# Last lane's residual placed in PSUM by VectorE, wider start-up products, and a new order of work, in an eight-core graph-network kernel

## The diff under test

The start-up products get a wide right side (the same two columns repeated 48 times); `a_y2_s` multiplies the unsplit input with the unsplit two columns; `warm` reads a constant of the program; the two middle chunks of the first lane's `a_y2_main` change places. For both graphs of `l3`, VectorE writes residual plus bias into PSUM (`c_x3b`), the last product adds onto it, and the norm reads PSUM; this takes its places from banks of `l0` and `l1`. `c_x3` is gone. The lists of all three compute engines are put in a new order.

```diff
-        WARM = 8, 3, 3
+        WARM = 10, 0, 2
+        WIDE = 48
+        one_c = nc.const_aps.tensor(1.0, [P, P])
+        def arrival(n, c):
+            return C - 1 - c if n == 1 else c
+        def s3_at(t, b):
+            return (l0.half(1, 1), l1.half(0, 1))[b] if t is l3 else t.half(b, 1)
+        def out_at(t, b):
+            return (l3, l0)[b].half(0, 0) if t is l3 else t.half(b, 0)
...
             def a_y2_s(t, b):
+                pe.wait_ge(wva_sb, 1)
                 for c in range(C):
-                    w_high, w_low = (w[:, 0:S] for w in weights(W_Y2, Y2W, c))
-                    mm = product(t.side[:, b, 0:S], (t.xa_hi[:, c, b, :], t.xa_lo[:, c, b, :]), (w_high, w_low),
-                                 False, c == C - 1)
+                    s_columns = w_raw[:, W_Y2 + c * Y2W:W_Y2 + c * Y2W + S]
+                    mm = pe.matmul(t.side[:, b, 0:S], t.xa_t[:, c, b, :], s_columns, start=False, stop=(c == C - 1),
+                                   skip_group_check=True)
                 mm.then_inc(y2_mm, 1)
...
             def c_s3(t, b):
                 pe.wait_ge(h_hi_ready[2], t.at(1))
-                if b == 1:
+                if t is l3:
+                    pe.wait_ge(y_ready[3], (l0, l1)[b].at(G, 2 - b))
+                elif b == 1:
                     pe.wait_ge(h_ready[2], t.at(1))
-                high_rows(t.half(b, 1), t.h2_hi, b, W_S3, D, True)
+                high_rows(s3_at(t, b), t.h2_hi, b, W_S3, D, True)
...
-            def c_x3(t, b):
-                pe.wait_ge(x3b_ready, t.at(1))
-                pe.matmul(t.half(b, 0), ident[:], t.yb[:, b, :], start=False, stop=False, skip_group_check=True)
             def c_out(t, b):
                 pe.wait_ge(s_ready[3], t.at(G, b + 1))
-                pe.matmul(t.half(b, 0), t.adj[:, b, :], t.s[:, b, :], start=not t.by_bank(b), stop=True,
+                if t is l3:
+                    pe.wait_ge(x3b_ready, t.at(1))
+                pe.matmul(out_at(t, b), t.adj[:, b, :], t.s[:, b, :], start=t is not l3, stop=True,
                           skip_group_check=True).then_inc(o_mm, 1)
             def warm(times):
-                pe.wait_ge(consts, 3)
                 for _ in range(times):
-                    pe.matmul(l2.quarter(0, 0), ones[:], ones[:], start=True, stop=True)
+                    pe.matmul(l2.quarter(0, 0), one_c, one_c, start=True, stop=True)
             def start():
...
-                        mm = pe.matmul(l1.bank(0)[:, 2 * m:2 * m + 2], wv_t[:, c, m * P:(m + 1) * P], aw_c[:, :, c],
-                                       start=(c == 0), stop=(c == C - 1))
+                        dst = l1.half(0, m)[:, 0:S * WIDE].rearrange("p (r s) -> p r s", s=S)
+                        both = aw_c[:, :, c].unsqueeze(1).broadcast_to([P, WIDE, S])
+                        mm = pe.matmul(dst, wv_t[:, c, m * P:(m + 1) * P], both, start=(c == 0), stop=(c == C - 1))
```

The order of TensorE's list at the start and at the end:

```diff
             a_xw1(l0, 1, [0])
-            warm(WARM[1])
             has_weights(0)
             a_xw1(l0, 0, [1])
             a_xw1(l0, 1, [1])
             warm(WARM[2])
+            has_weights(1, 1)
+            a_y2_main(l0, 0, 1)
+            a_y2_main(l0, 1, 1)
+            start()
             has_weights(1, 0)
             a_y2_main(l0, 0, 0)
             a_y2_main(l0, 1, 0)
-            start()
-            has_weights(1, 1)
-            a_y2_main(l0, 0, 1)
             start_bias()
-            a_y2_main(l0, 1, 1)
-            has_weights(1)
             a_y2_s(l0, 0)
             a_y2_s(l0, 1)
+            has_weights(1)
             a_y2(l1, 0)
...
             c_s3(l3, 1)
+            c_s3_lo(l3, 1)
             c_out(l3, 0)
-            c_x3(l3, 1)
-            c_s3_lo(l3, 1)
             c_out(l3, 1)
```

VectorE, in `c_x3b`, `norm_stats` and the end of its list:

```diff
             def c_x3b(t):
...
+                if t is l3:
+                    dve.wait_ge(s_ready[2], t.at(1))
+                    dve.wait_ge(y_ready[3], l0.at(G, 1))
+                    for b in range(G):
+                        op = dve.tensor_tensor(out_at(t, b), t.x3[:, b], b3_rows[:], ALU.add)
...
-                    if n == 3 and t.by_bank(b):
-                        y = t.ps
+                    if n == 3 and t is l3:
                         dve.wait_ge(o_mm, t.at(G, b + 1))
+                        y = out_at(t, b)
...
-            c_sum(l3, 0)
             norm_aggr(3, l2, [1])
             norm_stats(3, l3, [0])
```

More of the change, by code:

```diff
@@ L466, in has_weights @@
             def has_weights(n, part=None):
-                steps = 1 if n > 1 else n + C if part is None else part + 1
+                steps = 1 if n > 1 else n + C if part is None else arrival(n, part) + 1
                 pe.wait_ge(w_hi_ready[n], steps)
@@ L545, in a_xw0 @@
                 has_xa(t)
+                if t.n == 0:
+                    pe.wait_ge(zb_sb, 1)
                 if t.n == 1:
@@ L742, in start_bias @@
                 for c in range(C):
-                    mm = pe.matmul(l1.bank(1)[:, 0:2], bv_c[:, c:c + 1].broadcast_to([P, P]), aw_c[:, :, c],
-                                   start=(c == 0), stop=(c == C - 1))
+                    dst = l0.bank(0)[:, 0:S * WIDE].rearrange("p (r s) -> p r s", s=S)
+                    both = aw_c[:, :, c].unsqueeze(1).broadcast_to([P, WIDE, S])
+                    mm = pe.matmul(dst, bv_c[:, c:c + 1].broadcast_to([P, P]), both, start=(c == 0), stop=(c == C - 1))
                 mm.then_inc(zb_mm, 1)
@@ L794, in _ @@
             a_ty2(l0, 1)
+            a_ty2(l1, 0)
+            a_ty2(l1, 1)
+            a_rt(l0)
+            a_xw1(l1, 1)
+            a_y2(l2, 0)
+            a_tz(l0)
             a_xw0(l1, 0)
-            a_rt(l0)
-            a_ty2(l1, 0)
+            a_y2(l2, 1)
+            a_rt(l1)
             a_xw0(l1, 1)
[L799 to L803, removed]
             a_tz(l1)
+            a_si(l2)
             a_xw1(l2, 0)
+            a_x1t(l0)
             a_y2(l3, 0)
             a_xw1(l2, 1)
-            a_x1t(l0)
-            a_si(l2)
             a_y2(l3, 1)
@@ L823, in _ @@
             a_xct(l0)
+            a_xpt(l1)
             a_xp(l0)
+            a_xpt_lo(l1)
+            a_xw1(l3, 0)
+            a_xw1(l3, 1)
             a_xct(l1)
@@ L838, in _ @@
             a_tz(l3)
+            a_x1t(l2)
             a_xht(l0, 0)
             a_xht(l0, 1)
+            a_xpt(l2)
+            a_xpt_lo(l2)
+            a_xh(l0)
             a_xht(l1, 0)
             a_xht(l1, 1)
-            a_xh(l0)
-            a_x1t(l2)
-            a_xh(l1)
+            a_xp(l2)
             a_x1t(l3)
-            a_xpt(l2)
-            a_xpt_lo(l2)
+            a_xct(l2)
             a_xpt(l3)
             a_xpt_lo(l3)
-            a_xp(l2)
-            a_xct(l2)
+            a_xh(l1)
+            b_x2t(l0)
             a_xp(l3)
             a_xct(l3)
-            b_x2t(l0)
-            b_x2t(l1)
-            a_scores(l2, l3, 0)
             has_weights(4)
             b_qkv(l0, 0)
+            a_scores(l2, l3, 0)
             b_qkv_lo(l0, 0)
@@ L862, in _ @@
             b_qkv_lo(l0, 1)
+            b_x2t(l1)
+            c_ak(l0)
             a_scores(l2, l3, 1)
-            c_ak(l0)
+            c_wt(l0)
+            b_qkv(l1, 1)
+            b_qkv_lo(l1, 1)
             b_qkv(l1, 0)
             b_qkv_lo(l1, 0)
-            c_wt(l0)
             a_xht(l2, 0)
             a_xht(l2, 1)
-            b_qkv(l1, 1)
             a_xh(l2)
@@ L890, in _ @@
             b_qkv_lo(l3, 0)
+            b_qkv(l3, 1)
+            b_qkv_lo(l3, 1)
             c_wt(l2)
-            b_qkv(l3, 1)
             has_weights(6)
             c_s2(l0)
-            b_qkv_lo(l3, 1)
+            c_ak(l3)
             c_s2_lo(l0)
@@ L899, in _ @@
             c_h1(l1)
-            c_ak(l3)
+            c_wt(l3)
+            c_s3(l0, 0)
             c_h1_lo(l1)
@@ L904, in _ @@
             c_ax(l2)
-            c_wt(l3)
+            c_s3_lo(l0, 0)
+            c_s3_lo(l0, 1)
             c_s2(l1)
+            c_out(l0, 0)
+            c_s2_lo(l1)
             c_h1(l2)
             c_h1_lo(l2)
[L909 to L912, removed]
+            c_h2(l1)
+            c_out(l0, 1)
+            c_ax(l3)
             c_s2(l2)
-            c_h2(l1)
             c_s2_lo(l2)
-            c_ax(l3)
-            c_s3(l1, 0)
-            c_out(l0, 0)
             c_h1(l3)
@@ L1078, in c_s3 @@
                 act.wait_ge(s_mm[3], t.at(G, b + 1))
-                act.activation(t.s[:, b], t.half(b, 1), copy).then_inc(s_ready[3], 1)
+                act.activation(t.s[:, b], s3_at(t, b), copy).then_inc(s_ready[3], 1)
             load_first()
@@ L1086, in _ @@
             split_weights(0, 1)
+            split_weights(1, 1)
             split_weights(1, 0)
+            xa_hi(l1)
+            split_weights(1, 2)
+            split_weights(2)
             a_xw1(l0)
[L1089 to L1092, removed]
             a_y2(l0)
             bias_hi()
+            a_y2(l1)
             xa_hi(l2)
-            a_y2(l1)
             a_exp(l0)
+            a_exp(l1)
```

(131 more changed lines are left out.)

63 lines of the change are left out of this document (28 added, 35 removed).

## The computation

```python
x = layernorm(x + L0(x, adj))   # graph attention, 2 hops
x = layernorm(x + L1(x, adj))   # 8 heads, tanh(adj * scores)
x = layernorm(x + L2(x, adj))   # weighted values
x = layernorm(x + L3(x, adj))   # three graph convolutions

# L0: Xw = X @ Wv + bv; s_j = Xw @ aw[:d]; s_i = Xw @ aw[d:]
#     alpha = adj * exp(leaky_relu(s_j + s_i + ab)); T = alpha / rowsum(alpha)
#     relu(X Wk[0] + T X Wk[1] + T T X Wk[2] + bk)
# L3: relu(adj @ (x W1) + b1) -> relu(adj @ (. W2) + b2) -> adj @ (. W3) + b3
```

## Baseline

| what | value |
|---|---|
| time, median of 2 runs | 117.2 us (116.39, 118.02) |
| the profiled execution's own time | 114.48 us |
| span of its slowest core (all cores) | 112.7 us (110.7 to 112.7) |
| TensorE matmul busy | 104.9 us (93%) |
| weight loads busy | 96.7 us |
| VectorE busy | 85.9 us (76%) |
| ScalarE busy | 62.6 us (56%) |
| GpSimd busy | 16.3 us (14%) |
| chain that ended last | PE 77%, DVE 11%, ACT 4%, issue 3% |

### Its profile

The page is one execution under the profiler, slowest core; times in us unless marked ns, Lnnn a source line. Parts: engine busy times, 40 slices in busy tenths (PEclk is TensorE's granted clock), DMA queues, the critical chain, the costliest instruction groups (busy, mean ns, idle before and its releaser), DMA issues.

```text
span 112.7 us, 2466 instructions; the slowest of 8 cores (110.7 to 112.7 us)
## 1 busy us (share of the span) xinstructions
PE 104.9 (93%) x930; PEld 96.7 (86%) x930; DVE 85.9 (76%) x232; ACT 62.6 (56%) x143; POOL 16.3 (14%) x38
## 2 busy tenths in 40 slices
PE   5999999999999999999999988899999999999930
PEld 5998999998999888879988865889999998999910
DVE  0413548759797869999939799998997977899981
ACT  2703656103398717375683893457678676896310
POOL 6000000003200000040410000420220040132360
PEclk9999959999999999999999999999999999999999
DMA  2989998700000000000000000000000000002213
GB/s 72 209 238 306 313 250 239 258 0 0 3 6 0 0 0 0 6 3 6 0 0 0 6 0 0 0 3 6 0 0 0 0 0 6 0 0 93 93 63 123
DMA packets 5094, 6.48 MB, mean 57 GB/s; under 512 B 854, under 2 KB 3292, under 8 KB 5084
## 3 DMA queue, kind: packets, MB, share of 16 engines
q1 hardware_dynamic: 4652, 5.95, 18.6%
q10 hardware_dynamic: 432, 0.39, 1.0%
HBM read 5.29 MB, written 1.05 MB: 56 GB/s over the span
## 4 chain that ended last, share of the span: by engine, by line
PE 77%; DVE 11%; ACT 4%; issue 3%; POOL 2%; POOLq 1%; DVEq 0%; ACTq 0%
PE ps L403 6%; PE ps L445 6%; PE ps L404 6%; PE ps L405 6%; DVE space L1337 5%; PE ps L728 5%; PE ps L429 4%; PE ps L424 4%; PE ps L425 4%; PE ps L454 4%; PE ps L462 3%; PE ps L456 3%; PE ps L438 3%; PE ps L527 3%; PE ps L611 3%; PE ps L586 3%
## 5 line engine op out<-in xcount | busy, mean ns | idle before, releaser
L1568 POOL TENSOR_TENSOR rs<-mv,neg_half 128x2 f32<-128x2 f32 (+1 forms) x20 | 14.3, 717 | 93.1 <-DVE mv L1236 93.1
L403 PE MATMUL ps<-w_hi,split 128*128 128x256 f32 (+2 forms) x52 | 16.8, 324 | 0.3 <-issue 0.3
L404 PE MATMUL ps<-w_lo,split 128*128 128x256 f32 (+2 forms) x52 | 15.4, 296 | 0.0
L405 PE MATMUL ps<-w_hi,split 128*128 128x256 f32 (+2 forms) x52 | 15.3, 296 | 0.0
L424 PE MATMUL ps<-w_lo,split 128*128 128x256 f32 (+1 forms) x48 | 14.7, 327 | 0.0
L425 PE MATMUL ps<-w_hi,split 128*128 128x256 f32 (+1 forms) x48 | 13.3, 298 | 0.0
L1036 ACT ACTIVATE space<-space 128x1024 f32<-128x1024 f32 x8 | 8.5, 1058 | 7.6 <-DVE space L1337 7.4
L1246 DVE TENSOR_SCALAR space<-space,mv,rs 128x256 f32<-128x256 f32 x31 | 11.4, 403 | 1.5 <-POOL rs L1568 1.3
L1227 DVE BATCH_NORM_STATS2 stats<-space 128x6 f32<-128x256 f32 x31 | 11.9, 416 | 0.3
L403 PEld LDWEIGHTS ps<-w_hi,split 128*128 128x128 f32 x52 | 10.7, 205 | 0.9 <-issue 0.8
L1211 DVE TENSOR_TENSOR split<-ps,split 128x512 fp32r<-128x512 f32 x12 | 8.2, 680 | 3.7 <-ACT split L981 3.7
(11 more groups left out here) (99 smaller groups left out, 231.9 us busy)
## 6 DMA issues: line engine op xcount, KB each, us to landing
space<-in_pack SPq DMA_DIRECT2D x7, 256.0 KB, 6.6
w_raw<-in_pack SPq DMA_DIRECT2D x5, 256.0 KB, 6.9
out<-space SPq DMA_DIRECT2D x8, 128.0 KB, 1.7
space<-in_pack SPq DMA_DIRECT2D x6, 128.0 KB, 6.6
w_raw<-in_pack ACTq DMA_DIRECT2D x3, 128.0 KB, 3.8
w_raw<-in_pack SPq DMA_DIRECT2D x1, 384.0 KB, 6.3
wv_cols<-in_pack SPq DMA_DIRECT2D x1, 262.5 KB, 6.3
w_raw<-in_pack SPq DMA_DIRECT2D x1, 128.0 KB, 4.5
```

What stands on the lines that cost most here:

```text
L403: pe.matmul(dst, left[1], right[0], start=start, stop=False, skip_group_check=True)
L404: pe.matmul(dst, left[0], right[1], start=False, stop=False, skip_group_check=True)
L405: return pe.matmul(dst, left[0], right[0], start=False, stop=stop, skip_group_check=True)
L1568: pool.tensor_tensor(t.rs[n][:, part], t.mv[n][:, part, 1], neg_half[:, part], ALU.pow)\
```

## On the chip

Change in run time: -1.7%.

| what | before | after |
|---|---|---|
| median of all executions | 116.07 us (10 runs, 113.64 to 126.43) | 112.71 us (11 runs, 112.11 to 117.46) |
| ratio after to before | | 0.983, 95% interval 0.977 to 0.989 |
| profiled execution: time, slowest core | 114.48, 112.7 us | 112.22, 110.4 us |
| TensorE, VectorE busy on that core | 104.9, 85.9 us | 101.6, 84.5 us |

The ratio leaves out executions far above the fastest of the same kernel, while the medians count all; that is why they differ. The kernel is 1.7% faster by the ratio and 2.9% by the medians. In every execution the device time is the span of the slowest core plus 1.7 to 1.8 us, so what counts is what the slowest of eight cores does.

The account below looks back on a forecast made before the run. TensorE was taken as the bound; 1.7 + 0.45 + 0.4 = 2.55 us of 112.7 us (2.3%) gave 114.5 us on 117.2 us, set at 114.8 us as the new order may add waits; range 112.8 to 117.1 us.

Parts of the forecast that it names:

- The clock term: Start-up, 14.0 to 17.4 us: with 96-column products the clock stays high, 3.4 us of work take 1.7 us; 1.7 us gained.
- Four two-column instructions fewer: Start-up: eight two-column instructions remain of twelve; four fewer at 0.11 us each gain 0.45 us.
- The start of the second set of products: At about 9.21 us: fewer warm matmuls bring nothing, as TensorE idled 0.27 us until the second weights were split.
- The finish of the last lane: At the end: the identity matmul stands on the path ahead of the last low product; without it about 0.4 us go.
- The new order: Engine lists: can win or lose some tenths of a us, since VectorE is close to full and may add waits.
- The way to the slower side: Ahead of 9.2 us: longer weight wait, new 3.4 us clock fall, old dip stays; 119.5 us; slower by over 2%: 0.08.

## Afterwards

### Why the prediction was right in direction and size, and which steps failed

The forecast was 114.8 us after 117.2 us, that is 2.0% less, with a range of 112.8 to 117.1 us; measured were 1.7% less (0.983, interval 0.977 to 0.989) and a median of 112.71 us after 116.07 us, 2.9% less. The ratio times 117.2 us is 115.2 us, inside the range; the plain median lies 0.1 us under it. The total was near, but that is in part luck: it was put together from terms of which two were wrong (on a typical core the start was worth 0.7 us more, the finish next to nothing) and partly cancelled.

**Main cause.** TensorE's clock falls on far fewer cores. In the kernel before, three of eight cores of the profiled execution ran about 3.4 us at the lower level (granted clock 0.53 to 0.75 in the window from 14.0 to 17.5 us), reached everything behind it 1.5 us later, and were the three longest; the time is that of the slowest core. With the start-up products alone made 96 columns wide in the old kernel, no core dipped and the time was 113.40 us against 116.05 us (ratio 0.983, interval 0.974 to 0.992). With them alone made two columns wide again in the changed kernel, two of eight cores dipped and took 1.5 us longer each; its median was 113.68 us (111.88 to 117.83). The mean clocks of the other executions agree. In the traces no core without the fall read less than 0.985. A reading of 0.984 or less stood on 49 of 112 cores in 14 executions of the kernel before, in each execution on at least one, and on 4 of 96 cores in 12 executions of the changed kernel, the traced one among them. So the fall became rare and did not go away.

**The clock term (wide start-up products keep the clock high), forecast at 1.7 us.** Right in mechanism, measured at 1.5 us on a core that dips, and at 2.65 us between the plain medians with the wide products alone (1.7% by the ratio); most other executions of the kernel before had longer cores at a lower mean clock than the one that was read. What the forecast did not see is that it is a lottery among cores: five of eight did not dip, and read from one of those, the term would have been zero. It was read from the slowest core, which was the one that mattered.

**Four two-column instructions fewer, forecast at 0.45 us.** Right in size: from the first product with the second set of weights to the second lane's first product (128x258) it took 4.08 to 4.11 us before, on every core, and 3.65 us after on the three cores that did not wait between; 0.44 us. On the other five it took 3.93 to 4.83 us, so new waits took back some or all of it.

**The start of the second set of products, forecast to stay where it was: the fewer warm matmuls bring nothing, because TensorE stood idle for 0.27 us ahead of these products until their weights were split.** This step failed. The idle time was read rightly (on five of eight cores the products started 0.10 or 0.11 us behind the split), but the same change makes the weights ready earlier, and this term was put at nothing. The two chunks of that set changed places, and the chunk that is now needed first lands first (5.6 to 7.6 us instead of 6.8 to 8.2 us): its split was done at 6.64 to 8.52 us (middle 7.0) instead of 7.68 to 9.10 us (middle 8.6). Only with that can fewer warm matmuls count too, as on five of the eight cores TensorE now comes later than the split. These started at 7.06 to 8.62 us (middle 7.6) after 8.04 to 9.21 us (middle 8.7); with the wide products alone, old chunks and old warm matmuls, they started at 8.14 to 9.61 us (middle 8.6). No run takes the two parts of the new start apart. Together with the 0.45 us and new waits, the second lane's first product starts 1.1 us earlier, where 0.45 us had been forecast.

**The finish of the last lane (no identity matmul ahead of the last products), forecast at 0.4 us, on the path.** This step failed too. With the finish alone changed, in the old order, TensorE's last product ended 0.78 us earlier, counted from the second lane's first product, and VectorE's last row norm 0.03 us earlier. The 0.78 us are more than the identity matmul: an idle time of 0.47 us went too, in which TensorE had waited for ScalarE's copy. Before, VectorE was just in time for the last product (0.05 us behind it); with the product earlier it is VectorE's own list that ends last, and in the changed kernel it starts the last statistics 0.68 us behind TensorE. The forecast priced the matmul on TensorE and did not ask how much room VectorE had behind it.

**The new order, forecast at some tenths either way.** If anything it came out as a small loss, which is not clear of the noise: with the same start and finish, the old order gave a median core of 109.8 us over four executions and the new one 110.25 us, and times of 112.42 us (112.18 to 114.72) and 112.71 us (112.26 to 114.59). In the profiled executions the last row norm was no later in the new order (+95.98 against +96.09 us from the second lane's first product); the last stores took 0.3 us more.

The sum on the slowest core is 112.7 - 110.4 = 2.3 us: 1.0 us by the start, 1.5 us by the clock, less 0.25 us given back by order and finish. The whole new start in front of the old order and old finish gave 112.60 us against 116.05 us before, and the complete change gave 112.71 us: everything behind the start brought nothing that these runs can show.

**The way to the slower side** (a longer wait for weights brings a new dip at 9 us) did not happen: one core waited 1.39 us there, and its granted clock stayed at 1.00 until TensorE had ended. The same holds for the longest such wait in any trace, 2.01 us with the new start alone. The sum of that forecast was also off: 1.7 and 1 us on 117.2 us make 119.9 us, not 119.5.

What stays open: in 12 of 14 other executions of the kernel before, the slowest core took 113.2 to 116.1 us at a mean clock of 0.945 to 0.970, more than one dip of 1.5 us explains. In 3 of 12 executions of the changed kernel one core looked the same (113.5 to 115.7 us at 0.945 to 0.967). There is no trace of any of them, so where the clock fell there, and why a few cores still fall with wide products, is not shown. With the wide products alone no core of four executions had a mean clock under 0.987.

### What to carry to other kernels

When a kernel runs on several cores, read the span and granted clock of every core before pricing a term from the slowest one: a wait or a dip that only some cores show is a lottery that the slowest of eight nearly always loses, and removing it is worth its full size. Before calling the start of a product fixed by its weights, check whether the change asks for another chunk first: here the other one landed earlier on every core, and the products started 1.1 us earlier. Before crediting a shorter last product, look at how far behind it the engine of the next step starts: 0.05 us of slack there means that the gain ends with that engine. Where a stretch of two-column matmuls stands ahead of a fall of TensorE's clock, as it did here on each core that fell, repeating the columns is worth a try: 48 times as many took no more time, and the clock stayed up on all eight cores of the trace.

### What the runs showed of the hardware

TensorE was recorded as busy all the time ahead of the dip, and its clock fell all the same: what went before were matmuls with two columns, started every 0.11 us. Widened to 96 columns, eight of them still took 0.80 us from the first start to the next product's. Of cores with the same instructions some dipped and some did not, in one execution; the only difference found between them is in their start times, which the loads shift by up to 1.2 us, and the cores that dipped started their second set of products at 8.04, 8.40 and 9.21 us, among the others.

In the dip 256-column matmuls start every 0.21 us and otherwise every 0.12 us: the lower level (1.2 GHz) and the higher (2.4 GHz). The Trainium skill (TensorE: Matmul & The Clock Gate, part 1 on the HAM clock gate) gives these two as the states of the gate, half rate and full rate. By the pitches the trace agrees. The busy share does not tell the two kinds of core apart: in the kernel before, from 9.2 to 12.7 us, core 1, which dipped later, and core 0, which did not, were both busy for 3.50 of 3.50 us.

The granted clock does not show the cold start. On core 1 of the kernel before it reads 1.00 from 0 to 6.7 us, while the matmuls start every 0.21 us; on core 4 of the kernel after, the same matmuls start every 0.12 us from 5.33 us on. First before, then after:

```profile
6.04 0.41 PE L404 MATMUL ps<-w_lo,split 128*128 128x256 f32 x1
6.25 0.41 PE L405 MATMUL ps<-w_hi,split 128*128 128x256 f32 x1
```

```profile
5.56 0.28 PE L415 MATMUL ps<-w_hi,split 128*128 128x256 f32 x1
5.68 0.28 PE L416 MATMUL ps<-w_lo,split 128*128 128x256 f32 x1
```

Whether an earlier first matmul brings this is not shown. The first matmul came at 1.35 us before and at 0.78 us after, as it no longer waits for GpSimd's constant. But the cores differ: the 256-column matmuls still started every 0.21 us at 6.0 us or later on three of eight cores before and on one after, and on five of eight in the changed kernel with two-column products, whose first matmul came at 0.78 us too. Waits of TensorE, before and after:

```profile
PE ps L728 <- POOL neg_half L1575: 1.4, 1, 1.4
```

```profile
PE ps L742 <- PEq L1679: 0.8, 1, 0.8
```

Two-column and 96-column matmuls alike started every 0.11 us, each with its own weight load. The Trainium skill (TensorE: Matmul & The Clock Gate, section on LDWEIGHTS) gives the time of a weight load as the number of its columns divided by 1.2, in ns. For 128 columns that is an estimate of 107 ns, and the 0.11 us of the trace agree.
